# Attention with two PSUM rings: scores issued in pairs and row maxima in full two-bank units

## What was changed

- The scores of two heads, one on each row group, are issued one behind the other as a pair and wait together for two banks of the same ring of three. Where a group has at most 256 queries, the two pairs share two banks, and one exponential reads two heads.
- The maximum units are cut anew, so that each fills two banks: query tiles 0 and 2 (128 and 384 keys) share one, tile 1 takes both head pairs. There are 18 units a quad; the masks of one unit are written by matmuls with a broadcast operand. The maxima have four places a tile and are joined by one reduction.
- The order is written down as letters: s a pair of scores, m a unit, v the values of the group before, o a turned output, T the turned maxima. An ordinary group is pair, unit, pair, values, unit.
- All units of the first quad are spread over the last projections of v, and seven units of the second stand beside the move of the first maxima.

```diff
-UNITS = [(((0, 0), (4, 1)), (0, 1))] + [u for i in range(len(WIDE_UNITS)) for u in WIDE_UNITS[i:i + 1] + ZIP_UNITS[i:i + 1]]
-assert len(UNITS) == 19 and len(FIRST_UNITS) == 20
+FAR_UNITS = [((t,), 0, (j,)) for t in range(HT, NT) for j in BOTH]
+NEAR_UNITS = [[((b * HT, b * HT + 2), b, (j,)) for j in BOTH] + [((b * HT + 3,), b, (j,)) for j in BOTH] +
+              [((b * HT + 1,), b, BOTH)] for b in range(2)]
+assert len(UNITS) == 18 and sorted(UNITS) == sorted(FIRST_UNITS)
...
+ORDER = ("smsvo", "smTvsm", "smsvm", "smsvm", "smv", "sv", "smsvm", "smsvm", "smvo", "smv", "smsvm", "smsvm")
+ORDER_0 = ("mmTmmmmm", "", "", "", "", "", "smsvm", "smsvm", "smmv", "smv", "smsvm", "smsvm")
...
+def banks_of(s, score):
+    if score:
+        return (4, 5, 6, 2, 3) if s == NQ - 1 else (4, 5, 6)
+    return (0, 1, 2, 3) if s < NQ - 1 else (0, 1)
...
+def n_exps(u):
+    return QH if columns(u) > HALF // 2 else 2
...
+            first = at.get(ring, 0)
+            at[ring] = first + 2
+            taken = sorted(ring[i % len(ring)] for i in range(first, at[ring]))
+            free_a, free_b = (max(last[bank][i] for bank in taken) for i in range(2))
...
+            def wait_banks(what):
+                taken, used, read, n = FILLS[what]
+                atleast(pe, ring_a_used, used)
+                atleast(pe, probs_done, read)
+                return [bank[i] for i in taken]
...
-            def scores(s, u, h, slot):
-                    atleast(pe, probs_done, s * (NG * QH) + (QH * u + h + 1 - ago))
-                own, j = slice(h % 2 * RG, h % 2 * RG + N_ROWS), h // 2
-                ins = pe.matmul(ps[:, 0:width], rows[slot][own, 1, j, kt * P:(kt + 1) * P],
-                                rows[slot][own, 0, j, q0:q0 + width], start=True, stop=not diag)
-                for k in range(2 if diag else 0):
-                    own = slice(h % 2 * RG, (h % 2 + 1) * RG)
-                    ins = pe.matmul(ps[:, 0:P], mask[own, k, :], steps[own, k, :], start=False, stop=k == 1)
+            def scores(g, u, i):
+                slot, width, pairs = g % SLOTS, columns(u), (i,) if n_exps(u) == QH else BOTH
+                ps = wait_banks(("score", g, u, i))
+                for c, j in enumerate(pairs):
+                    for a in range(2):
+                        own = slice(a * RG, a * RG + N_ROWS)
+                        ins = pe.matmul(ps[a][:, c * width:(c + 1) * width], rows[slot][own, 1, j, kt * P:(kt + 1) * P],
+                                        rows[slot][own, 0, j, q0:q0 + width], start=c == 0,
+                                        stop=not diag and j == pairs[-1])
+                for k in range(2 if diag else 0):
+                    for a in range(2):
+                        own = slice(a * RG, (a + 1) * RG)
+                        dst = ps[a][:, 0:len(pairs) * width].rearrange("p (c w) -> p c w", w=width)[:, :, 0:P]
+                        ins = pe.matmul(dst, mask[own, k, :],
+                                        steps[own, k, :].unsqueeze(1).to_broadcast([RG, len(pairs), P]),
+                                        start=False, stop=k == 1)
```

More of the change, by code:

```diff
@@ L70, with blocks_of, places_of @@
 LN_INSIDE = {(0, 0): 1, (0, 1): 2, (1, 0): 5}
[L75 to L89, removed]
-UNITS = [(((0, 0), (4, 1)), (0, 1))] + [u for i in range(len(WIDE_UNITS)) for u in WIDE_UNITS[i:i + 1] + ZIP_UNITS[i:i + 1]]
-UNITS += ZIP_UNITS[len(WIDE_UNITS):]
-assert len(UNITS) == 19 and len(FIRST_UNITS) == 20
+BOTH = (0, 1)
+FAR_UNITS = [((t,), 0, (j,)) for t in range(HT, NT) for j in BOTH]
+NEAR_UNITS = [[((b * HT, b * HT + 2), b, (j,)) for j in BOTH] + [((b * HT + 3,), b, (j,)) for j in BOTH] +
+              [((b * HT + 1,), b, BOTH)] for b in range(2)]
+FIRST_UNITS = NEAR_UNITS[0] + FAR_UNITS + NEAR_UNITS[1]
+EARLY = len(NEAR_UNITS[0])
+UNITS = [u for i in range(EARLY) for u in [NEAR_UNITS[0][i]] + FAR_UNITS[i:i + 1] + [NEAR_UNITS[1][i]] +
+         FAR_UNITS[EARLY + i:EARLY + i + 1]]
+assert len(UNITS) == 18 and sorted(UNITS) == sorted(FIRST_UNITS)
+def blocks_of(unit):
+    tiles, half, pairs = unit
+    key = half * HALF
+    if len(tiles) == 2:
+        return [(0, P, tiles[0], key, pairs[0]), (P, HALF - P, tiles[1], key, pairs[0])], slice(0, 4, 3)
+    width = HALF // len(pairs)
+    diagonal = tiles[0] // HT == half
+    return [(i * width, width, tiles[0], key, j) for i, j in enumerate(pairs)], \
+        slice(2 // len(pairs) + (len(pairs) == 1), 4, len(pairs)) if diagonal else None
+PLACES = 4
+def places_of(unit):
+    tiles, half, pairs = unit
+    t = tiles[0]
+    first = (t % 2 * HT + t // 2) * PLACES
+    if len(tiles) == 2:
+        return slice(first + PLACES - 1, first + 2 * PLACES - 1)
+    return first + (PLACES - 1 if t % HT == 2 else half)
 KEY_GROUPS = [(b, kt, max(b * HALF, kt * P), kt // HT == b) for b in range(2) for kt in range((b + 1) * HT)]
@@ L99 @@
 LAG = 6
[L102 to L114, removed]
-    if s < 0:
[L116 to L148, removed]
@@ L151, with order_of @@
[L151 to L164, removed]
+ORDER = ("smsvo", "smTvsm", "smsvm", "smsvm", "smv", "sv", "smsvm", "smsvm", "smvo", "smv", "smsvm", "smsvm")
+ORDER_0 = ("mmTmmmmm", "", "", "", "", "", "smsvm", "smsvm", "smmv", "smv", "smsvm", "smsvm")
+def order_of(s):
+    if s < 0:
+        return [[("max", 0, k) for k in range(len(FIRST_UNITS))]]
+    places, units, outs = [], iter(range(len(UNITS))), iter(range(2))
+    for p, letters in enumerate(ORDER if s else ORDER_0):
+        g, u = (s, p - LAG) if p >= LAG else (s - 1, p - LAG + NG)
+        before = (g, u - 1) if u else (g - 1, NG - 1)
+        i, place = 0, []
+        for what in letters:
+            if what == "s" and 0 <= g < NQ:
+                place.append(("score", g, u, i))
+                i += 1
+            elif what == "v" and 0 <= before[0] < NQ:
+                place.append(("value",) + before)
+            elif what == "m" and s < NQ - 1:
+                place.append(("max", s + 1, next(units)))
+            elif what == "T" and s < NQ:
+                place.append(("maxT", s))
+            elif what == "o" and s > 0:
+                place.append(("out", s - 1, next(outs)))
+        places.append(place)
+    return places
@@ new lines, in units_of, with columns, exps_to, fills @@
+def units_of(g):
+    return UNITS if g else FIRST_UNITS
+def banks_of(s, score):
+    if score:
+        return (4, 5, 6, 2, 3) if s == NQ - 1 else (4, 5, 6)
+    return (0, 1, 2, 3) if s < NQ - 1 else (0, 1)
+def columns(u):
+    b, kt, q0, diag = KEY_GROUPS[u]
+    return (b + 1) * HALF - q0
+def n_exps(u):
+    return QH if columns(u) > HALF // 2 else 2
+PER_QUAD = sum(n_exps(u) for u in range(NG))
+def exps_to(g, u):
+    return g * PER_QUAD + sum(n_exps(v) for v in range(u))
+def fills():
+    last = {bank: (0, 0) for bank in range(7)}
+    table, at, used, read = {}, {}, 0, 0
+    for s in range(-1, NQ + 1):
+        for what in (w for place in order_of(s) for w in place if w[0] != "value"):
+            score = what[0] == "score"
+            ring = banks_of(s, score)
+            first = at.get(ring, 0)
+            at[ring] = first + 2
+            taken = sorted(ring[i % len(ring)] for i in range(first, at[ring]))
+            free_a, free_b = (max(last[bank][i] for bank in taken) for i in range(2))
+            if score:
+                table[what] = taken, free_a, free_b, read + 1
+                for bank in taken:
+                    read += 1
+                    last[bank] = 0, read
+            else:
+                used += 1
+                table[what] = taken, free_a, free_b, used
+                for bank in taken:
+                    last[bank] = used, 0
+    return table
@@ L167, in macaron_block @@
+FILLS = fills()
+EARLY_FROM = 5
 def macaron_block(nc, x_in, w_ffn, w_qkv, w_out, ln_w, ln_b, ident_in, steps_in, mask_in, floor_in,
@@ L672, in max_unit @@
+            def max_unit(g, k):
+                ps, slot = wait_banks(("max", g, k)), g % SLOTS
+                blocks, diagonal = blocks_of(units_of(g)[k])
+                for c, width, t, key, j in blocks:
                     for a in range(2):
                         own = slice(a * RG, a * RG + ROW_MAX)
[L674 to L677, removed]
@@ new lines, in max_unit @@
+                        ins = pe.matmul(ps[a][:, c:c + width], rows[slot][own, 0, j, t * P:(t + 1) * P],
+                                        rows[slot][own, 1, j, key:key + width], start=c == 0,
+                                        stop=diagonal is None and c + width == HALF)
+                for k in range(2 if diagonal else 0):
+                    for a in range(2):
+                        own = slice(a * RG, (a + 1) * RG)
+                        dst = ps[a].rearrange("p (c w) -> p c w", w=P)[:, diagonal, :]
+                        ins = pe.matmul(dst, steps[own, k, :],
+                                        mask[own, k, :].unsqueeze(1).to_broadcast([RG, dst.shape[1], P]),
```

(174 more changed lines are left out.)

101 lines of the change are left out of this document (23 added, 78 removed).

## The program it belongs to

```python
q, k, v = split(clip(x @ w_qkv.T, -8, 8)); q = layer_norm(q); k = layer_norm(k)
scores = einsum('bqhd,bkhd->bhqk', q, k) * HEAD_DIM ** -0.5
scores = where(causal, scores + slope[h] * (key - query), -inf)
probs = softmax(scores)
attn = einsum('bhqk,bkhd->bqhd', probs, v) @ w_out.T
```

## Where the time went without the edit

| | us |
|---|---|
| median of 3 runs | 784.1 (781.7 to 798.77) |
| profiled execution, own time | 780.53 |
| its span | 778.7 |
| TensorE matmuls busy | 748.2 (96%) |
| TensorE weight loads busy | 539.2 (69%) |
| VectorE busy | 447.8 (58%) |
| ScalarE busy | 357.3 (46%) |

### Its profile

One profiled execution on the slowest core, in us unless ns is written; L12 is line 12 of the kernel. 1 busy time (PEld: TensorE's weight loads), 2 busy tenths in 40 slices (PEclk: granted clock), 3 DMA queues, 4 the chain that ended last, 5 costly groups with the idle time before them and its releaser, 6 DMA issues.

```text
span 778.7 us, 12573 instructions
## 1 busy us (share of the span) xinstructions
PE 748.2 (96%) x4792; PEld 539.2 (69%) x4792; DVE 447.8 (58%) x617; ACT 357.3 (46%) x701; POOL 40.7 (5%) x73
## 2 busy tenths in 40 slices
PE   4999999999999987999999999998899999999998
PEld 3788887888888754555655555554488788888886
DVE  4734366544777568877677777760177543453443
ACT  3433224434166600566677676677624333333331
POOL 4100010000212120000000000000021000000000
PEclk9999999999999995899999999999999999999999
DMA  8222622222015572450441514001002223223241
GB/s 306 85 81 90 274 82 82 94 108 81 1 54 203 196 188 35 87 93 9 87 72 24 94 27 68 5 5 43 1 2 81 82 85 117 82 85 118 81 135 54
DMA packets 23870, 67.99 MB, mean 87 GB/s; under 512 B 3060, under 2 KB 12148, under 8 KB 23364
## 3 DMA queue, kind: packets, MB, share of 16 engines
q1 hardware_dynamic: 23824, 67.36, 29.9%
HBM read 56.60 MB, written 12.06 MB: 88 GB/s over the span
## 4 chain that ended last, share of the span: by engine, by line
PE 91%; DVE 4%; ACT 3%; DMA 1%; issue 1%; SPq 0%; ACTq 0%; DVEq 0%
PE ring_ps L546 13%; PE ring_ps L548 13%; PE ring_ps L547 12%; PE bank L736 9%; PE bank L721 9%; PE bank L546 7%; PE bank L547 7%; PE bank L548 7%; PE ring_ps L674 6%; PE bank L725 3%; DVE maxp L1125 3%; PE ring_ps L681 2%; ACT probs L914 1%; PE ring_ps L696 1%; PE bank L652 1%; DMA raw<-w_ffn 1%
## 5 line engine op out<-in xcount | busy, mean ns | idle before, releaser
L914 ACT ACTIVATE probs<-bank 128x512 f32<-128x512 f32 (+3 forms) x366 | 160.3, 496 | 114.9 <-PE bank L725 90.8
L1125 DVE TENSOR_REDUCE maxp<-ring_ps 128x2 f32<-128x1024 f32 (+4 forms) x153 | 171.1, 1158 | 53.8 <-PE ring_ps L681 28.0
L546 PE MATMUL ring_ps<-xnT_hi,gu_hi 128*128 128x512 f32 x352 | 140.0, 398 | 3.0 <-DVE xnT_lo L963 2.7
L548 PE MATMUL ring_ps<-xnT_hi,gu_lo 128*128 128x512 f32 x352 | 139.5, 396 | 0.0
L547 PE MATMUL ring_ps<-xnT_lo,gu_hi 128*128 128x512 f32 x352 | 139.3, 396 | 0.0
L721 PE MATMUL bank<-rows 54*128 54x512 f32 (+3 forms) x366 | 125.4, 412 | 1.6 <-ACT probs L914 1.4
L674 PE MATMUL ring_ps<-rows 52*128 52x512 f32 (+3 forms) x384 | 109.2, 451 | 7.4 <-DVE maxp L1125 7.3
L721 PEld LDWEIGHTS bank<-rows 54*128 54x128 f32 x366 | 60.5, 188 | 65.4 <-ACT probs L914 62.1
L1004 DVE TENSOR_TENSOR hid<-ring_ps,silu 128x512 f32<-128x512 f32 x44 | 30.4, 691 | 100.5 <-PE ring_ps L548 95.0
L839 ACT ACTIVATE hid_hi<-hid 128x512 fp32r<-128x512 f32 x44 | 27.8, 632 | 129.1 <-DVE hid L1004 129.1
L736 PE MATMUL bank<-probs,v_aug 128*32 128x512 f32 (+3 forms) x768 | 82.1, 499 | 3.4 <-ACT oT L898 2.1
(11 more groups left out here) (92 smaller groups left out, 872.7 us busy)
## 6 DMA issues: line engine op xcount, KB each, us to landing
raw<-w_ffn SPq DMA_DIRECT2D x44, 768.0 KB, 4.4
qk_scr<-parts SPq DMA_DIRECT2D x4, 2048.0 KB, 7.1
rows<-qk_scr SPq DMA_DIRECT2D x28, 256.0 KB
rows<-qk_scr SPq DMA_DIRECT2D x36, 128.0 KB
raw_qkv<-w_qkv SPq DMA_DIRECT2D x1, 3072.0 KB, 11.3
x_tok<-x SPq DMA_DIRECT2D x8, 256.0 KB, 5.6
y<-x_tok SPq DMA_DIRECT2D x8, 256.0 KB, 3.6
xn<-w_out SPq DMA_DIRECT2D x1, 1024.0 KB, 4.7
```

The costliest lines, as they stand in the source:

```text
L546: pe.matmul(dst, a_hi, b_hi, start=start, stop=False)
L548: return pe.matmul(dst, a_lo, b_hi, start=False, stop=stop)
L914: act.activation(probs[:, u % 3, h, 0:width], bank_b(s, u, h)[0][:, 0:width], ACT.Exp).then_inc(probs_done, 1)
L1125: dve.reduce_max(dst, src, AX_X).then_inc(ring_a_used, 1)
```

## Measured

Run time went up by 2.9%.

The changed kernel is slower: 804.41 us (798.16 to 808.97) beside 782.9 us for the kernel before, ratio 1.0286, 95% interval 1.0238 to 1.0334. One of the four executions of the kernel before was slow, 798.77 us, and the ratio leaves it out. The profiled execution took 804.95 us with a span of 803.2 us, 24.5 us over the 778.7 us of before.

A forecast was written before the change was run, and what follows sets the result against it. Attention was taken as bound by TensorE, in order, passing waits between VectorE and ScalarE, each needing some 24 us of a 31.5 us quad. 784.1 us less 24 (21 from 6.5 quads, some 3 elsewhere) gave 760 us, between 739 and 781.

The forecast's parts named there:

- 18 full units, the same reduction, shared exponentials, fewer masks: Attention quad: 16 exponentials (5.3 us) become eight (4.0 us), 40 mask matmuls fewer, 18 full units replace 19, reduction stays 1.22 us.
- A pair can start with only one exponential left running: Score ring of three banks: a pair takes two, so it starts only with one exponential (0.61 us) still running.
- Half of what could be saved is lost; 28.3 us a quad: Attention quad: the tighter ring loses half the possible saving; 28.3 us against 31.5, 3.2 us over 6.5 quads, 21 us.
- The first units give some us more: Outside the quads with maximum work: the last quad and the first units together save some 3 us more.
- The strongest way to the other side: an exposed wait of 0.3 us at each of some 20 pairs, 797 us: Two-bank wait idles ScalarE 6 us a quad against 3 to 4 removed; quad 33.5 us, kernel about 797; slower given 0.08.

## Review

### Why the prediction was wrong

I forecast 760 us, a gain of 3%; the kernel came out 2.9% slower than before. The main cause of the measured outcome is the sorting of the two banks of a score pair. In a ring of three it puts bank 6 last in every third pair, and the next pair needs just that bank, so it waits until ScalarE has read all that TensorE had made. With the banks left in ring order and nothing else changed the kernel took 788.6 us instead of 804.41, and its ratio to the kernel before fell from 1.0286 to 1.0057. In the trace of the changed kernel, the same exponentials waited 0.71 us in a quad where the pair ahead of them had its banks sorted out of ring order, and 0.34 us in the next. At full clock a quad (four heads of attention) took 32.7 to 34.0 us with the sorting, differently from quad to quad as the ring shifts, and 31.7 to 31.9 us without. With the sorting gone the kernel was still 0.6% slower than the one before, not 3% faster; that part of the forecast failed for another reason, the third point below.

Point by point:

- "18 full units, the same reduction, shared exponentials, fewer masks": right. ScalarE's work a quad fell from 21.7 to 20.6 us and 646 instructions went; the reduction stayed at 1.22 us. But it was work of an engine that waits: ScalarE's idle time in a quad of 33.6 us rose from 9.8 to 13.0 us.
- "A pair can start with only one exponential left running": this step failed. I took the banks in the order of the ring and did not follow the sorting through it; sorted, every third pair starts with none left. The cost that I did fear, two banks of three at once, is small: in ring order, and with each head waiting for its own bank alone, the kernel took 785.87 us, ratio 1.0055, where the ring order alone has 1.0057; its quads were 31.4 us long instead of 31.8.
- "Half of what could be saved is lost; 28.3 us a quad": this term was wrong even without the sorting. In ring order a quad took 31.8 us against 31.5 before, so the forecast 3.2 us a quad were lost whole. I compared the work of each engine (24 us) with the quad and called half of the difference recoverable. The work itself was put too high for ScalarE: two 512-column exponentials running take 1.08 us together, not 2 x 0.606, so a quad before held 21.7 us of it and more idle time than I had reckoned with. What the traces show in its place is the round trip: a pair gives ScalarE 1.08 us of work, while from the start of the values to the next pair's exponential pass 1.54 + 0.64 = 2.2 us, values and a unit included. With the values put ahead of the second pair, in ring order, the idle time on the two sides of that pair went from 0.28 + 0.94 to 0.76 + 0.23 us and the quad from 31.8 to 31.0 us: 0.5 us a quad better than before, a sixth of the 3.2 forecast. The whole kernel, with its slower start, took 786.11 us (1.0046).
- "The first units give some us more": wrong in sign, as far as the runs tell. Spread between the projections of v, they make TensorE wait 6.4 us for rows in the middle of them, and the first turned maxima came at 310.4 us instead of 307.1. Put back as before, on top of the ring order, the first maxima came at 304.4 us and the kernel took 782.82 us (1.0007), 0.5% less; the intervals of the two just overlap.
- "The strongest way to the other side: an exposed wait of 0.3 us at each of some 20 pairs, 797 us": near the 804.41 us measured, but partly by luck. The exposed wait was up to 0.5 us more at every third pair (0.64 us where the kernel in ring order has 0.16), 1.8 us a quad on average (33.9 against 32.1), and came from the sorting, not from the wait for two banks. The rest is made up by the savings that did not come and by the start.

By the profiled executions, the 24.5 us that the changed kernel is longer lie in three places: 8.3 us up to the last full-width values of the first quad (4.2 of them ahead of the first exponential), 11.9 us in the next five quads, 4.1 us behind.

TensorE's clock adds to the loss, and was in no term of mine. Before, the granted clock was 1.00 throughout 350 to 520 us, and the records show hardly a gap between matmuls (69.91 busy of 70 us). After, with gaps of 0.3 to 0.9 us ahead of many pairs, there are short stretches at half speed in the middle of the attention, 1.2 GHz instead of 2.4:

```profile
525.00:535.00 10.00, 8.93 (x67) 3.67 (x68) 5.99 (x5) 4.97 (x11) 0.00 (x0) 0.67 0.00 1
```

The values took 1.86 us there instead of 0.99. The Trainium skill describes such a thing in "TensorE: Matmul & The Clock Gate", section "A second HAM failure mode: psum-queue depth-cycling", for a bf16 kernel: frequent short idle times between groups of matmuls while cycling through PSUM banks make the clock swing. The trace agrees as far as the gaps and the drop to 0.67 go. That the gaps are the cause is not shown: with the ring order and each head waiting for its own bank, or with the values ahead, there are gaps too (66.6 and 64.6 us busy of 70), and the granted clock stayed at 1.00 from 330 to 540 us. The price can be read from two quads of the changed kernel whose banks fall alike, three quads apart: the one with such a stretch (0.66 over 390 to 400 us) took 35.8 us, the other, at full clock, 32.7.

What stays open: with ring order and the first units as before, the kernel is level with the kernel before (1.0007). That pairs and shared exponentials bring nothing in this order of the steps is thus measured. That the round trip is the reason is argued from the traces; the quads of 31.0 us with the values moved fit it, but no run took the round trip away. No run joined ring order, values ahead and the first units as before. By an estimate from the traces, 0.8 us on each of some six quads, it would be 5 us faster than the 782.82 us; so a gain of under 1% may lie there. A drained wait put into the kernel before, 8 times a quad, cost it 8.2%, of which the quads at full clock explain about half (5.3 us each); in that run TensorE was at half clock over 310 to 360 and 590 to 630 us, and why it fell there was not found out.

### What to carry to other kernels

When buffers of a ring are taken two at a time, write out which one each consumer reads last, over a whole turn of the ring: a harmless-looking sort made every third pair wait for an empty pipeline here, up to 0.5 us each and 2.3% of the kernel. When two engines hand short pieces to and fro, count the work in hand (1.08 us here) against the round trip of the producer, everything between included (2.2 us), before taking the sum of idle time for a gain. A step that only removes work from an engine that waits in every round bought nothing here. And read the length of one repeated round at full clock beside the kernel's time: the 0.8 us a quad that the moved values brought were hidden in the total by the scatter of its start and end.

### What was not expected of the hardware

A wait that empties the ring three banks deep cost 0.66 us each in the kernel before, where VectorE and ScalarE are each idle a quarter of the time or more: next to nothing of it was hidden. The second surprise is the half clock that can lie behind a short stop: after 6.4 us without a matmul the granted clock was 0.50 over 7 us, and matmuls of the projections that start 0.23 us apart at full clock started 0.43 us apart. The kernel before had no such stop and still fell to 0.53 and 0.50 over 290 to 300 and 300 to 310 us, after waits of 1.2, 0.6 and 0.6 us for the reductions (ahead of the matmuls at 288.7, 289.8 and 291.0 us).

The Trainium skill says in "TensorEngine Tiling (Array Packing)", section "PSUM Bottleneck", that tiling speeds up TensorE but not the emptying of PSUM, so that the copy out can become the limit. The trace agrees in part. With the scores of both row groups issued side by side, TensorE's busy time in 70 us fell from 69.91 to 59.94 us, and the time of a quad did not fall with it. But the engine that empties the score banks was not full either: ScalarE was idle 13.0 of 33.6 us, so what limits here is the waiting between the two and not the rate of the copy.
